# Attention pieces to GpSimd, convolution taps off GpSimd, and new step orders, in a fused unfold-attention and depthwise-convolution kernel

## The edit

Only the five lists of steps differ; the functions are the same. Counted in steps of each kind:

| steps | before | after |
| --- | --- | --- |
| `sub` on GpSimd / VectorE | 29 / 7 | 36 / 0 |
| `mul` on GpSimd / VectorE | 28 / 8 | 36 / 0 |
| `low` on GpSimd / VectorE | 24 / 12 | 36 / 0 |
| `pre` on GpSimd | 122 | 127 |
| strips by taps on GpSimd | 6 (48 taps) | 0 |
| strips by taps on VectorE | 18 | 23 |
| strips by matmuls on TensorE | 4 | 5 |

The two halves 0.0 and 1.0 have nine pieces of each of `sub`, `mul` and `low` (in the after kernel all on GpSimd), the other six halves have three. With no `ptap` there is no `signed` or `pctr` on ScalarE. `warm` steps ahead of the first broadcast go from 134 to 204, those at the end from 17 to 26. The lists cut to what matters (`a-b` is a range, `kind:image.half.piece` or `kind:image.strip.tap`):

```diff
 TENSOR = """
-log:1.1.4 warm:0.132-133 bcast:1.0-1 log:1.1.2 log:1.1.7 bcast:1.2 in:3.2 bcast:1.3 in:3.3 add:1.0 ga0:3 bcast:1.4-5
...
+warm:0.172-189 log:1.1.8 log:1.1.1 log:1.1.6 log:1.1.5 log:1.1.4 warm:0.190-195 log:1.1.7 log:1.1.2 warm:0.196-203
+bcast:1.0-2 add:1.0 bcast:1.3-4 add:1.1-2 bcast:1.5-6 add:1.3 log:2.0.0 log:2.0.8 bcast:1.7-8 add:1.4-5 log:2.0.3
...
 VECTOR = """
-max:0.0.2 Vr:0.0.3 sum:0.0.0-1 inv:0.0.0-1 sum:0.0.2 mul:0.0.2 inv:0.0.2 Vr:0.0.1 mul:0.0.3 logr:1.0.3 mul:0.0.8
-high:0.0.0-1 low:0.0.0 max:1.0.0 max:1.0.2 max:1.0.1 sub:1.0.6 Vr:1.0.0 sub:1.0.7 low:0.0.1 sub:1.0.2 Vr:1.0.1
-Vr:1.0.3 low:0.0.7 Vr:1.0.2 sum:1.0.2 pb:0.1 inv:1.0.2 sum:1.0.0-1 inv:1.0.0-1 mul:1.0.1 logr:0.1.0 high:1.0.2
-high:1.0.0 low:1.0.7 low:1.0.0 low:1.0.3 low:1.0.1 low:1.0.5-6 pb:1.1 max:0.1.1 max:0.1.0 max:0.1.2 sub:0.1.0
...
-product:3.61 tap:2.5.1 product:3.62 tap:2.5.2 product:3.63 tap:2.5.3-7 tap:2.6.0-7 rim:3.0-1 tap:3.0.0-7 tap:3.4.0-1
...
+pa:0.0 pb:0.0 normed:0.0 logr:0.0.0 logr:0.0.2 logr:0.0.4 logr:0.0.3 logr:0.0.5 logr:0.0.7 max:0.0.0-2 sum:0.0.0
+inv:0.0.0 sum:0.0.2 sum:0.0.1 inv:0.0.2 inv:0.0.1 high:0.0.0 logr:1.0.0 logr:1.0.3 logr:1.0.1 logr:1.0.6 logr:1.0.4-5
...
+product:3.63 tap:2.4.5-7 tap:2.5.0-7 tap:2.6.0-7 rim:3.0 tap:3.1.0-6 tap:3.0.0 tap:3.1.7 tap:3.0.1-5 tap:3.4.0
...
 GPSIMD = """
-diag:0 norm0:0 pa:1.0 pa:0.1 sub:0.0.5 sub:0.0.4 sub:0.0.2-3 sub:0.0.6-8 norm0:1 mul:0.0.0 mul:0.0.4-5 mul:0.0.1
-mul:0.0.7 mul:0.0.6 low:0.0.2 low:0.0.5 low:0.0.3 sub:1.0.0-1 sub:1.0.3-4 sub:1.0.8 low:0.0.4 low:0.0.6 low:0.0.8
-sub:1.0.5 pa:1.1 mul:1.0.7-8 mul:1.0.6 mul:1.0.2 mul:1.0.0 mul:1.0.3 mul:1.0.5 mul:1.0.4 low:1.0.2 low:1.0.8 low:1.0.4
-pa:2.0 norm0:2 sub:0.1.3 sub:0.1.6 mul:0.1.3 pre:1.0 pb:2.0 pre:1.1 mul:0.1.0 sub:1.1.3 pa:2.1 pre:1.6 low:0.1.0
...
-pre:3.34 ptap:2.2.5 pre:3.35-37 ptap:2.2.6 pre:3.38 ptap:2.2.7 pre:3.40-43 pre:3.45-58 pre:3.60-63 norm1:3 centre:3
-ptap:3.2.0-6 norm1:4 ptap:3.2.7 centre:4 ptap:3.5.0-7 ptap:4.2.0-7 ptap:4.5.0-7
+diag:0 norm0:0 sub:0.0.1-2 sub:0.0.5 sub:0.0.4 sub:0.0.8 sub:0.0.7 sub:0.0.0 pa:1.0 sub:0.0.6 pb:1.0 sub:0.0.3 pa:0.1
+mul:0.0.1 mul:0.0.0 mul:0.0.2 norm0:1 mul:0.0.5 mul:0.0.8 low:0.0.0 mul:0.0.7 low:0.0.2 mul:0.0.4 low:0.0.1 mul:0.0.3
+mul:0.0.6 pb:0.1 sub:1.0.0 low:0.0.4 sub:1.0.3 sub:1.0.2 low:0.0.7 low:0.0.6 sub:1.0.8 sub:1.0.6 low:0.0.5 low:0.0.8
+sub:1.0.7 sub:1.0.5 sub:1.0.4 low:0.0.3 sub:1.0.1 mul:1.0.7 mul:1.0.6 mul:1.0.8 mul:1.0.3-5 mul:1.0.2 mul:1.0.1
+mul:1.0.0 low:1.0.3 low:1.0.5 low:1.0.4 low:1.0.0 low:1.0.7 norm0:2 low:1.0.1-2 sub:0.1.6 sub:0.1.3 low:1.0.8
+sub:0.1.0 low:1.0.6 mul:0.1.6 mul:0.1.3 mul:0.1.0 low:0.1.6 sub:1.1.3 sub:1.1.6 low:0.1.3 low:0.1.0 mul:1.1.3 pre:1.7
...
+norm1:2 pre:3.6-11 centre:2 pre:3.14-26 pre:3.28-39 pre:3.41-43 pre:3.45-58 pre:3.60-62 norm1:3 centre:3 norm1:4
+centre:4
```

More of the change, by code:

```diff
@@ L85 @@
 SYNC = """
[L86 to L90, removed]
@@ L100 @@
[L100 to L104, removed]
@@ L110 @@
[L110 to L139, removed]
@@ new lines @@
+add:1.31 bcast:1.34 log:2.1.5 bcast:1.35 log:2.1.8 bcast:1.36 add:1.32 bcast:1.37 log:2.1.1 bcast:1.38 add:1.33-34
+log:2.1.7 bcast:1.39 log:2.1.4 bcast:1.40 add:1.35-37 bcast:1.41-42 add:1.38 log:2.1.3 bcast:1.43 add:1.39-40
+bcast:1.44 add:1.41 bcast:1.45 log:3.0.0 log:3.0.6 bcast:1.46 add:1.42 bcast:1.47 log:3.0.5 log:3.0.2 bcast:1.48
+add:1.43-44 log:3.0.7 bcast:1.49 log:3.0.1 addb:1.44 add:1.45 log:3.0.4 log:3.0.8 bcast:1.50-51 add:1.46-49 bcast:1.52
+log:3.0.3 bcast:1.53-55 add:1.50-51 bcast:1.56 add:1.52-54 bcast:1.57 add:1.55 bcast:1.58-59 add:1.56-57 bcast:1.60-61
@@ new lines @@
+add:1.58 bcast:1.62 add:1.59 bcast:1.63 addb:1.59 add:1.60 bcast:2.0-1 add:1.61-62 bcast:2.2 add:1.63 bcast:2.3
+V:2.1.0-1 add:2.0-2 bcast:2.4-5 V:2.1.2 add:2.3 ga1:1 bcast:2.6 add:2.4-5 bcast:2.7-8 log:3.1.0 log:3.1.4 bcast:2.9-10
+add:2.6-7 bcast:2.11 log:3.1.5 add:2.8 log:3.1.7 bcast:2.12-13 gb1:1 add:2.9 bcast:2.14 log:3.1.3 add:2.10 bcast:2.15
+add:2.11 bcast:2.16 log:3.1.1-2 add:2.12 bcast:2.17 V:2.1.3 log:3.1.6 addb:2.12 add:2.13-14 bcast:2.18 log:3.1.8
+bcast:2.19 add:2.15 bcast:2.20 add:2.16 bcast:2.21 add:2.17-19 bcast:2.22-23 add:2.20 bcast:2.24-25 add:2.21
@@ new lines @@
+bcast:2.26 add:2.22-24 bcast:2.27 add:2.25 bcast:2.28 add:2.26 bcast:2.29 add:2.27 bcast:2.30-31 addb:2.27 bcast:2.32
+add:2.28-30 bcast:2.33 add:2.31 bcast:2.34 V:3.0.0 bcast:2.35 V:3.0.3 bcast:2.36 V:3.0.2 V:3.0.1 bcast:2.37
+add:2.32-35 bcast:2.38 out:1.0 bcast:2.39 add:2.36 bcast:2.40 add:2.37-38 out:1.1 bcast:2.41-42 add:2.39 bcast:2.43
+add:2.40 bcast:2.44 add:2.41 bcast:2.45 add:2.42 bcast:2.46 add:2.43-44 bcast:2.47-48 addb:2.44 bcast:2.49 add:2.45-46
+bcast:2.50 out:1.2 bcast:2.51 add:2.47-48 bcast:2.52 add:2.49 bcast:2.53 add:2.50 bcast:2.54 add:2.51 bcast:2.55-56
@@ new lines @@
+add:2.52-54 bcast:2.57 add:2.55 bcast:2.58 add:2.56 bcast:2.59 add:2.57 bcast:2.60-61 add:2.58-59 bcast:2.62 out:1.3
+bcast:2.63 addb:2.59 bcast:3.0 add:2.60-61 bcast:3.1 add:2.62-63 bcast:3.2 V:3.1.0 bcast:3.3 ga1:2 add:3.0 bcast:3.4
+V:3.1.3 bcast:3.5 add:3.1-2 bcast:3.6 gb1:2 out:1.4 bcast:3.7 add:3.3 bcast:3.8 add:3.4 V:3.1.1 bcast:3.9 add:3.5
+bcast:3.10 add:3.6-8 bcast:3.11 V:3.1.2 bcast:3.12 add:3.9-10 bcast:3.13-14 add:3.11-12 bcast:3.15 out:1.5 bcast:3.16
+addb:3.12 bcast:3.17 add:3.13 bcast:3.18 add:3.14-15 bcast:3.19 add:3.16-17 bcast:3.20-21 add:3.18-19 bcast:3.22-23
@@ new lines @@
+add:3.20 bcast:3.24 add:3.21 bcast:3.25 add:3.22 bcast:3.26 add:3.23 bcast:3.27 add:3.24 bcast:3.28 add:3.25
+bcast:3.29 add:3.26 bcast:3.30 add:3.27 out:1.6 bcast:3.31 in:4.3 bcast:3.32 in:4.2 addb:3.27 add:3.28-30 in:4.4
+add:3.31 in:4.6 bcast:3.33 in:4.5 bcast:3.34 in:4.0 bcast:3.35 add:3.32-34 bcast:3.36-37 add:3.35 bcast:3.38 ow:4.0
+bcast:3.39 add:3.36 bcast:3.40 add:3.37 bcast:3.41 add:3.38 ow:4.2 bcast:3.42 out:2.1 bcast:3.43 add:3.39-40
+bcast:3.44-45 add:3.41-42 bcast:3.46 add:3.43-44 bcast:3.47 in:4.1 out:2.0 bcast:3.48 addb:3.44 add:3.45-47
@@ new lines @@
+bcast:3.49-50 add:3.48 ow:4.1 bcast:3.51-52 add:3.49 out:2.2 add:3.50 bcast:3.53-54 add:3.51 bcast:3.55-56 add:3.52-54
+bcast:3.57 add:3.55 bcast:3.58 out:2.3 add:3.56 bcast:3.59 add:3.57 bcast:3.60 add:3.58 bcast:3.61 add:3.59
+bcast:3.62-63 addb:3.59 add:3.60-63 out:2.4 warm:3.0-5 ga1:3 warm:3.6-7 ow:4.5 ow:4.4 warm:3.8-11 gb1:3 warm:3.12-16
+ow:4.6 ow:4.3 out:2.5 warm:3.17-18 ga1:4 warm:3.19-21 out:2.6 warm:3.22-25 conv:3.2.0 gb1:4 conv:3.2.1 conv:3.5.0
+out:3.1 conv:4.2.0-1 out:3.0 conv:4.2.2 conv:3.5.1 out:3.4 out:4.2 conv:3.5.2 out:3.3 conv:3.2.2 out:3.5 conv:4.3.0
@@ L181 @@
-logr:1.1.1 sum:0.1.1 sum:0.1.0 inv:0.1.1 sum:0.1.2 product:1.0-1 inv:0.1.0 product:1.2-3 max:1.1.1 product:1.4-5
-high:0.1.0 low:0.1.3 product:1.6-7 sum:1.1.1 product:1.8 inv:1.1.1 product:1.9 max:1.1.2 max:1.1.0 product:1.10-12
-inv:0.1.2 product:1.13 sum:1.1.2 product:1.14-15 sum:1.1.0 product:1.16 inv:1.1.0 product:1.17 inv:1.1.2
-product:1.18-21 high:1.1.2 product:1.22 high:1.1.0 product:1.23-25 low:1.1.6 product:1.26-29 max:2.0.0 product:1.30
-max:2.0.1 product:1.31 max:2.0.2 sum:2.0.0 inv:2.0.0 sum:2.0.1 mul:2.0.0 product:1.32-33 sum:2.0.2 product:1.34-36
@@ L186 @@
-inv:2.0.1 product:1.37 inv:2.0.2 product:1.38 mul:2.0.6 product:1.39-42 logr:2.1.7 product:1.43-44 low:2.0.6
-product:1.45-46 max:2.1.2 product:1.47 max:2.1.1 max:2.1.0 sub:2.1.3 product:1.48-49 sum:2.1.1 product:1.50 sum:2.1.0
-product:1.51-52 sum:2.1.2 inv:2.1.0 product:1.53-56 max:3.0.0-2 product:1.57-58 sum:3.0.0 product:1.59 inv:3.0.0
-product:1.60-62 sum:3.0.2 inv:2.1.1 inv:3.0.2 product:1.63 product:2.0-1 sum:3.0.1 inv:2.1.2 inv:3.0.1 product:2.2
-mul:3.0.3 product:2.3-5 Vr:2.1.2 product:2.6-8 logr:3.1.0 product:2.9 logr:3.1.7 product:2.10-12 high:3.0.2
@@ L191 @@
-product:2.13-15 high:3.0.0 rim:1.0 product:2.16-19 Vr:2.1.3 logr:3.1.6 product:2.20 tap:1.0.0 product:2.21 tap:1.0.1
-product:2.22-23 tap:1.0.2-3 max:3.1.0 product:2.24 tap:1.0.4 product:2.25 max:3.1.1 product:2.26-28 tap:1.0.5
-max:3.1.2 product:2.29-30 sum:3.1.0 product:2.31 inv:3.1.0 product:2.32-33 mul:3.1.0 product:2.34-35 Vr:3.0.1
-tap:1.0.6 product:2.36 tap:1.0.7 product:2.37 tap:1.1.0 product:2.38 tap:1.1.1 product:2.39 tap:1.1.2 product:2.40
-tap:1.1.3 product:2.41 tap:1.1.4 product:2.42 tap:1.1.5 product:2.43 tap:1.1.6 product:2.44 tap:1.1.7 product:2.45
@@ new lines @@
+logr:0.1.8 logr:0.1.2 pb:1.1 logr:0.1.7 pa:2.0 max:0.1.0 max:0.1.2 max:0.1.1 sum:0.1.2 sum:0.1.1 inv:0.1.2 inv:0.1.1
+sum:0.1.0 inv:0.1.0 high:0.1.2 logr:1.1.5 pb:2.0 pa:2.1 max:1.1.1 product:1.0-2 max:1.1.2 product:1.3-4 sum:1.1.1
+max:1.1.0 product:1.5-6 inv:1.1.1 sum:1.1.2 product:1.7-8 inv:1.1.2 logr:2.0.3 logr:2.0.2 product:1.9 logr:2.0.4
+product:1.10-13 sum:1.1.0 inv:1.1.0 product:1.14-15 logr:2.0.6 max:2.0.0 product:1.16 max:2.0.1 product:1.17 max:2.0.2
+product:1.18-21 sum:2.0.2 product:1.22 sum:2.0.0 product:1.23-24 sum:2.0.1 product:1.25-26 inv:2.0.0 product:1.27-28
@@ new lines @@
```

(10 more changed lines are left out.)

142 lines of the change are left out of this document (73 added, 69 removed).

## What the kernel has to compute

```python
x = x + L0(gn(x));  x = x + L1(gn(x))
# L0
v_patch = pad(x @ W_v)[:, ii, jj, :]                 # 3x3 patches, stride 2
a = softmax((x_pool @ W_a + b_a) * 8 ** -0.5)        # 28*28 windows, 12 heads, 9 x 9
y = fold(einsum('bnpqk,bnpkd->bnpqd', a, v_patch)) @ W_o + b_o
# L1
k = sign(clip(w, -1, 1));  out = depthwise_conv_3x3(x, k)     # SAME, stride 1
```

## The kernel as it stood

| quantity | value |
| --- | --- |
| median of 3 runs | 500.81 us (500.31 to 503.64) |
| profiled execution, time | 501.41 us |
| its span, slowest core | 499.6 us (cores 494.6 to 499.6) |
| PE busy | 461.7 us, 92% |
| DVE busy | 442.5 us, 89% |
| POOL busy | 378.6 us, 76% |
| ACT busy | 288.1 us, 58% |
| granted TensorE clock, means of the cores | 0.980 to 0.987 |
| chain of waits that ended last | PE 52%, POOL 16%, DVE 11%, issue 9%, ACT 5%, DMA 4% |

### One profiled run, no edit

One profiled execution on the slowest core, in us unless ns is written; L12 is line 12 of the kernel. 1 busy time (PEld: TensorE's weight loads), 2 busy tenths in 40 slices (PEclk: granted clock), 3 DMA queues, 4 the chain that ended last, 5 costly groups with the idle time before them and its releaser, 6 DMA issues.

```text
span 499.6 us, 6214 instructions; the slowest of 8 cores (494.6 to 499.6 us)
## 1 busy us (share of the span) xinstructions
PE 461.7 (92%) x1906; PEld 258.1 (52%) x1906; DVE 442.5 (89%) x490; ACT 288.1 (58%) x462; POOL 378.6 (76%) x324
## 2 busy tenths in 40 slices
...
GB/s 159 190 31 113 98 196 109 114 28 0 65 86 115 114 6 101 52 0 50 60 97 1 1 101 135 28 0 99 159 25 14 14 16 28 16 0 14 56 69 83
...
## 3 DMA queue, kind: packets, MB, share of 16 engines
...
## 4 chain that ended last, share of the span: by engine, by line
PE 52%; POOL 16%; DVE 11%; issue 9%; ACT 5%; DMA 4%; SPq 1%; POOLq 0%; ACTq 0%; DVEq 0%
PE acc L1226 24%; PE bc L1208 11%; POOL home L892 7%; PE side L1184 4%; DVE prod L1111 4%; PE side L1192 3%; POOL part L613 3%; PE acc L1224 3%; DMA part_stash<-part 3%; POOL att L604 2%; PE bc L1184 2%; PE acc L1274 2%; DVE top L1092 2%; PE side L1157 2%; POOL prod L885 2%
## 5 line engine op out<-in xcount | busy, mean ns | idle before, releaser
L1226 PE MATMUL acc<-prod,wo 128*128 128x392 f32 x524 | 196.2, 497 | 2.3 <-POOL prod L885 2.3
L1111 DVE TENSOR_TENSOR prod<-bc,VAL 128x784 f32<-128x784 f32 x192 | 180.2, 962 | 15.0 <-PE bc L1208 11.0
L885 POOL TENSOR_TENSOR prod<-prod 128x392 f32<-128x392 f32 x122 | 126.8, 1050 | 55.9 <-DVE prod L1111 55.7
L1226 PEld LDWEIGHTS acc<-prod,wo 128*128 128x128 f32 x524 | 96.3, 190 | 61.8 <-POOL prod L885 10.7
L1208 PE MATMUL bc<-stack,sel 128*128 128x392 f16 x432 | 100.6, 337 | 10.1 <-DVE prod L1111 9.0
L1208 PEld LDWEIGHTS bc<-stack,sel 128*128 128x128 f16 x432 | 39.7, 98 | 77.3 <-DVE prod L1111 30.0
L1121 DVE SCALAR_TENSOR_TENSOR strip<-XP,taps,strip 96x448 f32<-96x448 f32 x98 | 66.5, 678 | 7.2 <-ACT strip L1012 6.1
L613 POOL TENSOR_TENSOR part<-att,part 108x1260 f16<-108x1260 f32 (+3 forms) x24 | 62.9, 2633 | 6.7 <-ACT part L635 3.1
L626 ACT ACTIVATE att<-side,ba 108x392 f32<-108x392 f32 (+1 forms) x48 | 45.1, 981 | 28.6 <-PE side L1184 27.5
L892 POOL TENSOR_TENSOR home<-home,signed 96x448 f32<-96x448 f32 x48 | 54.9, 1146 | 7.5 <-ACT signed L1027 3.9
L604 POOL TENSOR_TENSOR att<-att,top 108x504 f32<-108x504 f32 (+3 forms) x28 | 47.3, 1705 | 8.2 <-ACT top L981 7.9
...
## 6 DMA issues: line engine op xcount, KB each, us to landing
...
```

Source lines behind the costliest of these rows:

```text
L885: nc.gpsimd.tensor_tensor(p[:, 0, :], p[:, 0, :], p[:, 1, :], ALU.add).then_inc(done("gpsimd", ("pre",)), 1)
L1111: nc.vector.tensor_tensor(prod[:, slot_no(i, g) % PRODUCTS, :, :].rearrange("c a (i j) -> c a i j", j=WIN), b, v, ALU.mult).then_inc(done( ...
L1226: last = nc.tensor.matmul(acc[0:LANES, 0:UNIT], wo[:, :], prod[:, slot_no(i, g) % PRODUCTS, a, :], start=False, stop=s == LAST[c] and a == ...
```

## A guess before measuring

Three stretches set the time: attention before the first product, TensorE and VectorE nine tenths busy to about 436 us, then the end's taps and stores. 500.8 + 10 - 5 + 2 = 508 us, 8 times in 10 between 499 and 517.

## On the chip

The edit cost 3.1% of the run time.

The changed kernel took 516.94 us (median of 4 runs, 515.78 to 518.56) against 500.87 us for the kernel before in the same comparison: a ratio of 1.0314 (95% interval 1.0272 to 1.0356), 16.1 us slower. The forecast was 508 us. Some executions fall into a slower state of the chip; the ratios here leave them out, the medians in microseconds don't.

A forecast was written before the change was run, and what follows sets the result against it.

The forecast's parts named there:

- The start: Stretch until about 100 us, attention of image 0 half 0 and image 1 half 0: first product +10 us.
- GpSimd's extra work: Before the first product, 5 differences, 4 products and 9 low parts taken over from VectorE: about 25 us more on GpSimd.
- VectorE was taken to be quieter: Before the first product: VectorE without its share after 82.5 us, so GpSimd's operations may shrink to their early cost.
- three differences ahead of the last low part: On GpSimd before the first product: differences of image 0 half 1 ahead of its last low part, about 5 us.
- The long stretch: About 100 to 436 us, TensorE and VectorE nine tenths busy: five fewer matmuls -2 us, moved inputs and logits about -3.
- The end: Taps of images 3 and 4, then stores: VectorE's 72 taps end near 497 instead of 495.4 us, +2 us.
- from 449 us on: At the end: the time from which VectorE's 72 taps of images 3 and 4 were taken to run.
- The forecast's own 46 us: At the end: length of VectorE's 72 taps, at 0.72 us in a chain, 0.60 to 0.65 with two strips alternating.
- The rival, 499 us: GpSimd at uncontended pace, products within 3 us of before, long stretch gains 5 us: about 499 us; no separate chance given.

## Afterwards

### Why the prediction was right in its direction and too small

The direction was right, 500.9 to 516.9 us, slower by 16.1; the forecast of 508 had less than half of that. By the medians of the cores the changed kernel loses 17.4 us before the first product, gets 9.5 back up to the last one, and loses 6.4 behind it. The main cause of the slowdown is the late first product, and what makes it late is the order of the new lists: with the 18 moved pieces cut to almost nothing in those lists (57.3 us of attention work on GpSimd ahead of the first product, 51.9 in the kernel before, 73.9 in the changed one), the first product came at 117.7 us, still 16.5 later than before. The 18 pieces are enough for a slowdown too, but in the old order: with only this assignment changed the kernel took 514.20 us against 504.87, 1.8% more, and its first product came 9.9 us later (against a profile of the kernel before from another comparison, in which that kernel took 4 us less; so this and the 16.5 us can be some 3 us too large). The two overlap and don't add up. Of the 14.3 us in all, 7.9 are what is left of the late start at the last product, and 6.4 belong to the end. Not all of a late start stays: with the first product 3.4 us earlier, 1.5 were left at the last one.

- **The start: +10 us was forecast for the first product, and it came 17.4 us later.** This is the step that failed first: it priced the start as GpSimd's chain alone. GpSimd's extra work was put at 25 us and was 22.0 (73.9 less 51.9), and in the old order the +10 comes true as 9.9 us. But in the new order the first product doesn't wait for that work. Image 2's norm on GpSimd came only 1.2 us later than before (91.5 us). Behind it ScalarE has squares of image 3 and all exponentials of half 0.1 ahead of its copies of the logits of half 1.1, which began at 104.3 us instead of 91.8, and TensorE has all nine banks of those logits ahead of the first broadcast, where before had seven. So the broadcast came 14.4 us later (114.3), 1.37 us behind the last bank, on every core and in every run with this start. The last 3 us are two poolings and a maximum ahead of the first product on VectorE: with the products put first, it came 0.65 instead of 4.29 us behind the broadcast, 3.4 us earlier in all, and the kernel took 514.42 us. With the last low parts put ahead of image 2's norm and the differences of half 0.1, they ended 8.5 us earlier, but the norm came 4.2 us later, and the first product came at 120.4 us. Which of the places in the lists would give back the 14.4 us was not tried: neither the copies of half 1.1 nor the broadcasts were moved.
- **VectorE was taken to be quieter with 18 pieces less. It wasn't:** it also got 16 more copies of logits ahead of the first product, which the forecast doesn't have, and was busy for 86.2 us up to there, against 84.6. The pieces did shrink on GpSimd, a low part of two rows from 1832 to 1402 ns. What works beside them changed in kind, not in amount: the copies read the logits from PSUM, the pieces had both inputs in SBUF.
- **The forecast took three differences ahead of the last low part as a cost of about 5 us in a chain of GpSimd.** They do stand in the chain, but through ScalarE and TensorE; taking them and the norm out of the low parts' way brought nothing.
- **The long stretch: −5 us was forecast, −9.5 came** (the delay fell from 17.4 to 7.9 us), half of it before product 1.32 of image 1. With the assignment alone nothing came back (+9.9 at the first product, +11.3 at the last), so it belongs to the new orders, the shift of other work off VectorE and the five more sums; which of these was not separated. In one comparison of the two, the new lists with the assignment were 8.6 us behind the old ones with it at the first product and 1.1 us ahead at the last. So by the last product the new lists have made good what they cost at the start beyond the assignment.
- **The end: +2 us was forecast, +6.4 came** (68.9 us from the last product, before 62.5). The failed step is "from 449 us on". That is where image 3's rims are made in the kernel before (448.4 us on its slowest core, 11.3 us behind the last product); VectorE's taps of image 3 began there at 454.94 us, 17.8 us behind the last product. The forecast's own 46 us from 454.94 on end at 501 instead of 495.4 (and 449 and 46 make 495, not 497). In the changed kernel the first tap of image 3 comes 17.8 us behind the last product as well, at 465.5 us on its slowest core, and the 72 taps took 47.1 us: VectorE's last tap ends 64.9 us behind the last product, where before GpSimd's ended at 58.3 and VectorE's at 54.7. The 19 taps of image 2 that are left over, 13 before, don't explain the loss: they make the rims late (16.6 us behind the last product instead of 11.3), but before, VectorE stood idle there for ScalarE's first strip. With 11 left over the rims came 4.8 us sooner and the end took 68.8 us all the same. Nor do the 72 taps alone: with a third of them cut to an eighth the end took 67.1 us, as VectorE then waited for ScalarE (10.4 instead of 3.1 us) and TensorE was busy for 62 of 67 us. With the old lists for the end behind the new ones it took 70.3. What takes 6.4 us is a set of chains of about equal length over VectorE, ScalarE and TensorE. Which change alone would give them back stays open.
- **The rival, 499 us, was partly right in its conditions:** GpSimd did run at the quicker pace, and the long stretch gained more than 5 us. Its other condition, products within 3 us of before, missed by 14.

The Trainium skill, page "GPSIMD Engine Reference", section "Engine selection", puts two-input elementwise work on GpSimd at about twice VectorE's time. Here a product of two rows with the inverse took 1054 ns on GpSimd in the changed kernel and 738 on VectorE in the kernel before, 1.43 times as much; the measurement decides for this size.
